# Relational layers of a graph network: counts folded into the one-hots, projection kept feature-major

### What is the reference?

```python
m = relu(h[src] + xe)                       # one message per edge
seg = etype * n + dst                       # 8 relations
sums = segment_sum(m, seg, R * n)
cnt = segment_sum(ones, seg, R * n)
mean = sums / maximum(cnt, 1.0)[:, None]
out = einsum('rnd,rdo->no', mean.reshape(R, n, -1), w) + h @ rt + b
h = (out - mu) * rsqrt(var + 1e-5) * gamma + beta   # mu, var over the nodes
# relu between the two layers
```

### Which lines change?

Before the first relational loop, the inverse counts are transposed and stored to a DRAM table with one row of 256 values per window. In the loop SyncE loads, for every step, the window's row broadcast to all partitions (128 KB in SBUF, ring of eight), and the one-hot is made as (key equals) times (inverse count), so the arena holds means. The node stage works feature-major: for each chunk of four blocks, nine products (eight relations and the root, weights as the stationary operand) sum in one PSUM bank; statistics come from bn_stats on the banks; ScalarE applies scale and shift; TensorE transposes back and VectorE copies out. The table of the next layer is stored in two parts. Core of the diff:

```diff
@@ queue of SyncE
                 def half(h, i, par):
                     tiles = registers(sp, tileB, h, NT)
+                    windows = registers(sp, blkB, h - 1, NBB)
                     for k in range(H8):
                         sp.wait_ge(ev(ph + ".step_done"), at(ph + ".step_done", H8 * h + k + 1))
-                        sp.dma_start(ring_xe[:, s, :], xe[bass.ds(tiles[k] * P, P), :]).then_inc(xe_in[s], 16)
+                        edge_rows(h, k, par * H8 + k, tiles[k])
+                        inverses(k, windows[k])
+                def inverses(k, window):
+                    sp.dma_start(ring_inv[:, k, :], inv_tab[bass.ds(window, 1), :].broadcast_to([P, SEG])).then_inc(inv_in[k], 16)
...
+            sp.wait_ge(ev("rel0.taken"), at("rel0.taken", early // CHUNK))
+            sp.dma_start(h_tab[0:early * P, :].rearrange("(b p) f -> p b f", p=P), H[:, 0:early, :]).then_inc(ev("rel1.table"), 16)
+            sp.wait_ge(ev("rel0.taken"), at("rel0.taken", NCK))
+            sp.dma_start(h_tab[early * P:NP, :].rearrange("(b p) f -> p b f", p=P), H[:, early:NB, :]).then_inc(ev("rel1.table_b"), 16)
@@ TensorE, before the loops
+            for c in range(NCK):
+                for j, b in enumerate(range(NB)[chunk_blocks(c)]):
+                    last = nc.tensor.transpose(bank[c][:, j * P:(j + 1) * P], H[:, b, :], ident[:, :])
+                last.then_inc(ev("rel0.featT"), 1)
+            pe.wait_ge(ev("rel0.featT_made"), at("rel0.featT_made", NCK))
@@ TensorE, node stage
-                    for r in range(R):
-                        nc.tensor.matmul(bank[1 + 3 * par + r // 4][:, (r % 4) * D:(r % 4 + 1) * D], acb[par][:, r * P:(r + 1) * P], wrel[:, r, :],
-                                         start=True, stop=True)
...
+                windows = acc1.rearrange("p (w r n) -> p r w n", r=R, n=WB)
+                for c in range(NCK):
+                    n, w0 = chunk_width(c), CW // WB * c
+                    for r in range(R):
+                        nc.tensor.matmul(bank[c][:, 0:n], wrel[:, r, :], windows[:, r, w0:w0 + n // WB, :], start=(r == 0), stop=False)
+                    nc.tensor.matmul(bank[c][:, 0:n], wrel[:, R, :], featT[:, chunk_cols(c)], start=False, stop=True).then_inc(ev(ph + ".chunk_done"), 1)
+                for c in range(NCK):
+                    pe.wait_ge(ev(ph + ".normed"), at(ph + ".normed", c + 1))
+                    for j, b in enumerate(range(NB)[chunk_blocks(c)]):
+                        last = nc.tensor.transpose(bank[c][:, j * P:(j + 1) * P], featT[:, b * P:(b + 1) * P], ident[:, :])
+                    last.then_inc(ev(ph + ".back"), 1)
@@ ScalarE, node stage
-                act.wait_ge(ev(ph + ".centred"), at(ph + ".centred", 1))
-                act.activation(scratch, Y[:, :, :], ACT.Square).then_inc(ev(ph + ".squared"), 1)
...
+                for c in range(NCK):
+                    act.activation(featT[:, chunk_cols(c)], bank[c][:, 0:chunk_width(c)], (ACT.Relu, ACT.Identity)[l],
+                                   bias=tiny[:, 7:8], scale=tiny[:, 6:7]).then_inc(ev(ph + ".normed"), 1)
@@ VectorE, loop
-                    v.tensor_scalar(ring_oh2[:, s, :], iota_key[:, :, :].rearrange("p r n -> p (r n)"), locB[:, bass.ds(step, 1)], None, ALU.is_equal)\
-                        .then_inc(ev(ph + ".hot_made"), 1)
+                    dve.wait_ge(inv_in[k], inverses_seen(ph, h + 1))
+                    v.scalar_tensor_tensor(ring_oh2[:, s, :], iota_key[:, :, :].rearrange("p r n -> p (r n)"), locB[:, bass.ds(step, 1)],
+                                           ring_inv[:, k, :], ALU.is_equal, ALU.mult).then_inc(ev(ph + ".hot_made"), 1)
@@ VectorE, node stage
-                        v.tensor_tensor(parts[par][:, 4 * j:4 * j + 4, :], bank[1 + 3 * par + j][:, :].rearrange("p (r f) -> p r f", r=4),
...
-                    v.tensor_reduce(Y[:, bass.ds(n, 1), :].rearrange("p a f -> p (a f)"), parts[par].rearrange("p r f -> p f r"), AX.X, ALU.add)\
-                        .then_inc(ev(ph + ".proj_read"), 1)
...
+                for c in range(NCK):
+                    dve.wait_ge(ev(ph + ".chunk_done"), at(ph + ".chunk_done", c + 1))
+                    v.bn_stats(stats[:, c, :], bank[c][:, 0:min(CW, N - CW * c)]).then_inc(dve_done, own.up())
...
+                for c in range(NCK):
+                    dve.wait_ge(ev(ph + ".back"), at(ph + ".back", c + 1))
+                    blocks = chunk_blocks(c)
+                    back = bank[c][:, 0:chunk_width(c)].rearrange("p (b f) -> p b f", f=D)
+                    if l == 0:
+                        v.tensor_copy(H[:, blocks, :], back).then_inc(ev("rel0.taken"), 1)
+                    else:
+                        v.tensor_tensor(X[:, blocks, :], X[:, blocks, :], back, ALU.add).then_inc(ev("rel1.taken"), 1)
+                        dve.wait_ge(ev("rel1.taken"), at("rel1.taken", c + 1))
+                        for b in range(NB)[blocks]:
+                            v.bn_stats(stats[:, b, :], X[:, b, :]).then_inc(dve_done, own.up())
```

More of the change, by code:

```diff
@@ L52 @@
 RW_MAX = 137
+CHUNK = 4
+NCK = -(-NB // CHUNK)
+CW = CHUNK * P
 class Count:
@@ L107, in gnn_kernel @@
         inv_cnt = sb("inv_cnt", [P, NB, R])
+        ring_inv = sb("ring_inv", [P, H8, SEG])
+        bnc = sb("bnc", [P, 3])
+        tiny = sb("tiny", [P, 8])
+        groups = sb("groups", [P, 4, 2 * NCK])
+        inv_tab = nc.dram_tensor("inv_table", (NB * (P // WB), SEG), F32).ap()
         dis = sb("dis", [P, NB])
         st = sb("st", [P, 4, NB])
-        small = sb("small", [P, 512])
+        small = sb("small", [P, NB * 4])
         stats = sb("stats", [P, NB, 6])
-        block_sum = sb("block_sum", [P, D])
         ring_g = rings[:, 0:2048].rearrange("p (s f) -> p s f", s=16)
@@ L120, in gnn_kernel @@
         prod = rings[:, 7168:8192].rearrange("p (s f) -> p s f", s=8)
-        acb = [rings[:, j * 1024:(j + 1) * 1024] for j in range(2)]
         h_fix = [rings[:, 2048 + j * P:2048 + (j + 1) * P] for j in range(2)]
         hT_fix = [rings[:, 2304 + j * P:2304 + (j + 1) * P] for j in range(2)]
-        parts = [rings[:, 2560 + j * (R + 2) * D:2560 + (j + 1) * (R + 2) * D].rearrange("p (r f) -> p r f", r=R + 2) for j in range(2)]
+        featT = Y[:, :, :].rearrange("p b f -> p (b f)")
+        invT = Y[0:NB, 0:R, :]
         bank = [ctx.enter_context(nc.psum_tensor(f"bank{i}", [P, 512], F32)) for i in range(8)]
@@ L177, in gnn_kernel @@
         PHASES = ["sum", "rel0", "rel1", "gcn", "att0", "att1"]
-        RELS, ATTS, PROJ = ("rel0", "rel1"), ("att0", "att1"), ("rel0", "rel1", "gcn", "att0", "att1")
+        RELS, ATTS = ("rel0", "rel1"), ("att0", "att1")
         halves_of = {ph: HALVES_B if ph in RELS else HALVES_A for ph in PHASES}
-        LOADS = ("table", "w", "w_root", "row0", "row1", "row2", "w0", "w1", "w2", "w3", "b0", "b1", "b2", "b3")
+        LOADS = ("table", "table_b", "w", "w_root", "row0", "row1", "row2", "w0", "w1", "w2", "w3", "b0", "b1", "b2", "b3")
         def total(stage, event):
@@ L207, in total @@
             if event in ("h_fixed", "hT_done", "hT_made", "proj_done", "proj_read"):
-                return NB * (stage in PROJ)
-            if event in ("sums_fixed", "root_copied"):
-                return NB * (stage in RELS)
+                return NB * (stage in ("gcn",) + ATTS)
+            if event in ("featT", "featT_made"):
+                return NCK * (stage == "rel0")
+            if event in ("chunk_done", "normed", "back", "taken"):
+                return NCK * (stage in RELS)
             if event in ("picked", "read"):
@@ L214, in total @@
                 return 1 * (stage in ("list0", "list1"))
-            if event in ("centred", "squared"):
+            if event == "scaled":
                 return 1 * (stage in RELS)
-            if event == "blocks_summed":
-                return 2 * (stage in RELS)
             if event in ("var", "root"):
@@ L229, in total @@
             if event == "zeroed":
-                return 1 * (stage in RELS)
+                return 2 * (stage in RELS)
             if event == "over":
-                return 1 * (stage in PROJ)
+                return 1 * (stage in ("gcn",) + ATTS)
             if event in LOADS:
-                of = dict(table=PHASES, w=("rel0", "rel1", "gcn"), w_root=RELS, row0=("rel0", "rel1", "gcn"), row1=("rel0", "rel1", "gcn"),
+                of = dict(table=PHASES, table_b=("rel1",), w=("rel0", "rel1", "gcn"), w_root=RELS, row0=("rel0", "rel1", "gcn"), row1=("rel0", "rel1", "gcn"),
                           row2=("rel0", "rel1", "gcn")).get(event, ATTS)
@@ L266, in gnn_kernel @@
         xe_in = [ev(f"edge_rows_in{k}") for k in range(16)]
+        inv_in = [ev(f"inverses_in{k}") for k in range(H8)]
         def rounds_before(ph, par, phases=PHASES):
@@ L276, in edge_rows_seen, with inverses_seen @@
             return 16 * (rounds_before(ph, par, ["rel0", "rel1"]) + i)
+        def inverses_seen(ph, h):
```

(158 more changed lines are left out.)

53 lines of the change are left out of this document (4 added, 49 removed).

### What does the profiler show before the change?

One profiled execution on the slowest core, in us unless ns is written; L12 is line 12 of the kernel. 1 busy time (PEld: TensorE's weight loads), 2 busy tenths in 40 slices (PEclk: granted clock), 3 DMA queues, 4 the chain that ended last, 5 costly groups with the idle time before them and its releaser, 6 DMA issues.

```text
span 4502.6 us, 73107 instructions
## 1 busy us (share of the span) xinstructions
PE 3067.1 (68%) x12255; PEld 2075.0 (46%) x12256; DVE 2921.8 (65%) x8899; ACT 982.5 (22%) x3628; POOL 2834.8 (63%) x2906
## 2 busy tenths in 40 slices
PE   5888866777785577777636666537667765766675
PEld 5777753333335233333524444316555553555553
DVE  5222237777778677777862222268888886888787
ACT  0000002222223222222310000014444442222222
POOL 3777776777771577777017777716666652666664
PEclk7555556666659666666855555568988887888888
DMA  2221114333340333333112112113333322333332
GB/s 68 52 52 52 52 40 112 104 105 104 105 92 0 100 105 104 104 104 104 6 28 52 52 52 53 49 52 88 90 89 91 90 76 72 89 88 89 87 89 75
DMA packets 288760, 339.79 MB, mean 75 GB/s; under 512 B 63778, under 2 KB 226780, under 8 KB 288732
## 3 DMA queue, kind: packets, MB, share of 16 engines
q0 software_dynamic: 107520, 250.80, 20.6%
q1 hardware_dynamic: 181212, 88.70, 6.9%
HBM read 324.53 MB, written 14.71 MB: 75 GB/s over the span
## 4 chain that ended last, share of the span: by engine, by line
POOL 32%; issue 22%; PE 15%; DVE 13%; DMA 11%; ACT 4%; DVEq 2%; POOLq 1%; ACTq 0%; SPq 0%
POOL rings L403 32%; DMA rings<-h_table,idx 7%; PE bank L636 5%; DMA rings<-kv_table,idx 3%; PE bank L735 3%; ACT arena L530 2%; DVE Y L994 1%; PE bank L677 1%; PE bank L651 1%; DVE arena L1153 1%; PE bank L579 1%; DVE arena L903 1%; PE bank L705 1%; DVE rings L1116 1%; PE bank L698 1%
## 5 line engine op out<-in xcount | busy, mean ns | idle before, releaser
L403 POOL DMA_INDIRECT rings<-h_table,idx x1968 | 1865.3, 948 | 903.6 <-issue 802.4
L403 POOL DMA_INDIRECT rings<-kv_table,idx x928 | 930.6, 1003 | 614.6 <-issue 348.2
L636 PE MATMUL bank<-rings 128*128 128x256 f32 x2080 | 1022.6, 613 | 361.5 <-ACT rings L456 202.4
L903 DVE TENSOR_TENSOR arena<-bank,arena 128x256 f32 (+2 forms) x1504 | 577.2, 384 | 986.5 <-PE bank L579 437.3
L579 PE MATMUL bank<-rings 128*128 128x128 f32 x1856 | 722.8, 494 | 319.7 <-DMA rings<-h_table,idx 267.0
L636 PEld LDWEIGHTS bank<-rings 128*128 128x128 f32 x2080 | 469.2, 274 | 913.9 <-DVE arena L903 702.6
L579 PEld LDWEIGHTS bank<-rings 128*128 128x128 f32 x1856 | 468.0, 313 | 517.4 <-DMA rings<-h_table,idx 376.3
L456 ACT ACTIVATE rings<-rings 128x128 f32<-128x128 f32 x1040 | 321.1, 309 | 823.4 <-DVE rings L976 816.1
L976 DVE TENSOR_TENSOR rings<-rings 128x128 f32<-128x128 f32 x1040 | 306.4, 295 | 216.7 <-DMA rings<-h_table,idx 206.3
L705 PE MATMUL bank<-arena,rings 128*128 x1888 | 308.0, 313 | 151.6 <-ACT rings L517 151.6
L735 PE MATMUL bank<-arena,rings 128*128 128x137 f32 (+1 forms) x1856 | 318.6, 339 | 115.5 <-DVE arena L1153 63.4
(11 more groups left out here) (186 smaller groups left out, 2919.0 us busy)
## 6 DMA issues: line engine op xcount, KB each, us to landing
rings<-in_edge_attr SPq DMA_DIRECT2D x1040, 64.0 KB, 1.9
rings<-h_table,idx POOLq DMA_INDIRECT x1968
rings<-kv_table,idx POOLq DMA_INDIRECT x928
kv_table<-arena SPq DMA_DIRECT2D x2, 3200.0 KB, 11.1
h_table<-H SPq DMA_DIRECT2D x3, 1600.0 KB, 7.3
h_table<-arena SPq DMA_DIRECT2D x1, 1600.0 KB, 7.1
out<-X SPq DMA_DIRECT2D x1, 1536.0 KB, 6.9
wrel<-in_L_gnn_weight SPq DMA_DIRECT2D x2, 512.0 KB, 5.5
```

The costliest lines, as they stand in the source:

```text
L403: nc.gpsimd.indirect_dma_start(out=ring[:, s, :], out_offset=None, in_=table, in_offset=bass.IndirectOffsetOnAxis(ap=idx[:, par, k:k + 1], ...
L636: nc.tensor.matmul(bank[k][:, 0:SEG], ring_xe[:, s, :], ring_oh2[:, s, :], start=True, stop=True)\
L903: v.tensor_tensor(a, bank[(per * par + k) % 8][:, 0:width], a, ALU.add).then_inc(ev(ph + ".added"), 1)
```

### How long did it take before?

| what | before |
|---|---|
| median of 3 runs | 4507.54 us (4505.87 to 4515.43) |
| span of the profiled execution | 4502.6 us |
| PE / DVE / ACT / POOL busy | 68% / 65% / 22% / 63% |
| DMA, indirect gathers | 107520 packets, 250.80 MB, 20.6% |
| DMA, hardware queue | 181212 packets, 88.70 MB, 6.9% |

### What happened to the run time?

New time over old: 1.0257, so slower.

The changed kernel takes 4620.94 us, median of 4 runs (4616.71 to 4635.58), against 4506.7 us before (4 runs): ratio 1.0257, 95% interval 1.0227 to 1.0286. It is 114 us slower, where 4420 us was forecast. The profiled execution is one of 4635.58 us, the longest of the four.

The account below looks back on a forecast made before the run. The prediction took GpSimd's gathers to pace the edge loops, with serial node stages behind them. Savings of 60 and 50 us less 7 gave 103 us removed; dearer loops took back 15: 4420 us, range 4375 to 4500.

Parts of the forecast that it names:

- The node stage: Serial chain between edge loops: first layer 143 us to 83, about 60 less; 50 taken for the second layer.
- 7 lost before the first loop: Ahead of the first edge loop: transposing all features before it opens costs about 7 us.
- The products: In the node stage: TensorE runs 9 x 3200 columns back to back, 225 pieces of 0.25 us, about 57 us.
- The old loop's pace: Edge loop of 520 steps in each of two layers: paced by GpSimd's gathers at 1.25 us a step.
- VectorE has room: In the edge loop: the one-hot grows from 364 ns to about 423 ns, which fits under 1.25 us.
- the sum for SyncE's queue: Edge loop: 0.69 us own work, 0.43 second load, 0.1 to 0.15 around it: 1.22 to 1.27 us a step, 15 us lost.
- The other side: Edge loop: SyncE's queue becomes the limit at 1.4 us a step, adding 156 us, kernel 4560 us; chance of slower 0.13.

### Why was the prediction wrong?

**The main cause: 1040 loads that each read one 1 KB DRAM row 128 times.** Each brings a row of inverse counts to all partitions. With them the edge loop takes 1.49 us a step, with loads of the same size from 128 different, adjacent pieces 1.31, without loads 1.28, and before the change 1.255. Neither repetition nor bytes alone do it: loads that bring only the first 64 bytes of the row to every partition also take 1.31. The repeated read costs 1.49 - 1.31 = 0.18 us a step, about 190 us over 1040 steps. The whole kernels agree: 4620.9 us with the row broadcast, 4418.6 with different pieces, a difference of 202 us. With the same tensor as source, one piece read for all partitions instead of 128 pieces took the kernel from 4418.6 to 4975.4 us. Without that one property of the source, by the one run with different pieces, the change would have made the kernel about 2% faster.

**The price per packet shows it.** Over 500 us the 16 DMA engines have 8000 us of time between them. In the kernel before, the edge rows took 18.3% of it for 57276 packets (800 to 1300 us; packets, MB, share):

```profile
q1 hardware_dynamic: 57276, 26.10, 18.3%
```

That is 8000 x 0.183 / 57276 us = 26 ns each. With the row broadcast issued by ScalarE, on a queue of its own, it is 8000 x 0.484 / 49606 = 78 ns. For different pieces, taking off half the packets at 26 ns, (8000 x 0.508 - 55048 x 0.0256) / 55048 = 48 ns. One 1 KB piece of the edge rows, read for all partitions, comes in the same way to 109 ns. So a 1 KB packet costs about twice a 512 byte one when sources differ, and three to four times when they are one row. These averages hold 16 packets of 4 bytes in every 144. The trace's records of the 1 KB packets alone show that the price is a tail: the median is 46 ns with the row broadcast and with different pieces alike, but the longest tenth takes 192 ns or more with the broadcast, and the means are 86 and 54.

**The node stage was right in kind and too small.** The node stage is the serial work between one edge loop and the next. The forecast was 60 us from the first layer's stage, 50 from the second's and 7 lost before the first loop. Measured: 67.5 us (143.2 to 75.7), 72.0 us (176.7 to 104.7), and 2.4 us gained. The products came out at 51 us (1485.2 to 1536.5) against 57. In the second layer the gain covers the normalisation behind the stage too, whose statistics are now taken chunk by chunk. So 142 us went where 103 were forecast; without these 39 us the kernel would have missed the forecast by still more.

**The old loop's pace was right, and so was that VectorE has room.** The forecast took the loop to be paced by GpSimd's gathers at 1.25 us a step, and the new one-hot to fit beside them. The one-hot was sized at 423 ns and took 481. With it in the loop and no loads the step went from 1.255 to 1.28 us, about 24 us over both loops. The gathers themselves grew by that much, from 953 to 975 ns each; that it is the one-hot that lengthens them is not shown by any run.

**The step that failed is the sum for SyncE's queue.** It put the second load at its issue, 0.43 us, and 0.1 to 0.15 us around it, and came to 1.22 to 1.27 us a step and a loss of 15 us. Measured: 1.49 us a step, and the two loops lost 258 us. Two things went wrong. The small one: SyncE's own pace with two issues is 1.31 us (measured with loads of 64 bytes a partition, where it never waits). The timeline shows a pair of issues every 1.11 us, and 1.6 us more at each half of eight steps, where two lists are read at 0.52 us each. That is about 30 us. The large one, 0.18 us a step and about 190 us: the sum priced the issue and not the service. The new load triples the bytes of its queue, and nothing in the sum asked how long the DMA engines need for them; the issue time of a broadcast load in a quiet stretch says nothing of that.

**The other side was named, with the wrong reason.** The forecast's way to slower was this queue as the loop's limit at 1.4 us a step and a kernel of 4560 us, for twice the issues and three times the bytes. Its loads are the limit, at 1.49. But twice the issues cost 0.03 us a step, and three times the bytes, from different sources, nothing on top of that.

**The sum, as measured.** Node stages and start -142 us; loops +24 (the step without loads) +31 (issues) +190 (repeated reads); together +103, against +114 between the medians. The profiled loops lost 13 us more than these three terms.

**Rivals that fell.** With the inverse loads issued by ScalarE, SyncE waits again for 202 of 500 us and the step is still 1.45 us, so the issuing engine is not the limit. The Trainium skill, "DMA: Bandwidth & Descriptors", section "Rules for kernel authors", says that spreading loads over issuing engines brings no bandwidth, since all run on the same 16 DMA engines; the trace agrees, at 1.45 us a step against 1.49. The same section warns that a zero-stride broadcast of fewer than 16 copies as the outermost dimension of a load keeps it on at most that many engines. Here the outermost dimension has 128 copies, and the packets are 288 a step both with the row broadcast (96448 / 334) and with different pieces (110096 / 382), so nothing here points to that. A ring of sixteen rows instead of eight left the time at 4625.5 us, so the lead is not the limit either. Nor is TensorE's clock: its mean granted share of full speed over 500 us of the loop is 0.65 before and 0.57 after, but with ScalarE issuing it is 0.67 and the step still 1.45 us.

What stays open: why one place in DRAM costs more than another (78 ns a packet for the inverse table, 109 for the piece of the edge rows), why only some reads of one row are slow, and where in the memory or the path the reads of one row get in each other's way.

### What carries over to other kernels?

A load inside a loop has three prices, and each is read from another row: the issuing queue's own time a step (its waits tell how much is free), the DMA engines' time for its packets (queue share over packets), and its lead. A load that broadcasts one DRAM row to all partitions is not priced by its bytes: here it took 78 ns a packet against 48 for different rows, and became the limit of a loop whose DMA engines had been 38% busy. Where an engine has to wait on loads from a queue that never waits itself, vary the source, the size and the issuer one at a time before blaming the issue rate.

### What did the runs show of the hardware that was not expected?

Reading one 1 KB piece 128 times moved fewer bytes in a given time than reading 128 pieces: 53.36 MB on the queue in 500 us against 75.22, with the engines counted busier (65.5% against 50.8%). Not every repeated read is dear. By the trace's packet records, averaged over stretches of 10 us, a 1 KB packet took 49 to 186 ns with the one piece, 54 to 131 ns with the rows of the inverse table, and 50 to 57 ns with different pieces.

A tiny VectorE operation hung behind GpSimd. In the changed node stage a tensor_scalar of 14 elements took 6.63 us; the same line took 0.23 us in the second layer, where GpSimd was idle. Timeline rows, first layer:

```profile
1526.82 18.83 POOL L440 MEMSET arena<- 128x20480 f32 x2 [60.66 <-PE bank L697]
...
1537.38 6.63 DVE L1034 TENSOR_SCALAR groups<-stats,tiny 128x14 f32<-128x14 f32 x1
```

It ends at 1544.0, just as the second of the two GpSimd memsets that clear the arena starts (1543.9). The kernel before has the same ahead of the first loop (10.96 us for a 25-element tensor_scalar). The Trainium skill, "SBUF — State Buffer", section "Who interferes with whom", says that such an operation in its two-port mode and a GpSimd operation lock each other out for a whole instruction; these rows agree. The early start of the memset thus gave back 6 us of the stage.
